# Graph passes of a GNN kernel: at most two gathers in flight in place of a stop at every twelfth

## Chip, cores and metric

One core of a Trainium2 chip runs the whole program. The metric is the device time of one execution in microseconds. The kernel before takes 5799.0 us, the median of three runs (5791.4 to 5812.16).

## What is computed

A block on 6250 nodes of 256 features, with 106,250 edges (each of 50,000 drawn pairs in both directions, and a loop at each node), sorted by target:

```
x = x + hypergraph_conv_twice(layernorm(x))        # the four graph passes
x = x + lstm_with_attention(layernorm(x))
x = x + graph_attention(layernorm(x))
x = x + mixture_of_experts(layernorm(x))

def _hypergraph_conv(x, hei, W, b, ...):
    xw = x @ W.T
    edge_feat = b_inv[:, None] * segment_sum(xw[src], he)
    out = d_inv[:, None] * segment_sum(edge_feat[he], src)
    return out + b
```

The two convolutions make four passes, each a segment sum of rows over all edges, divided by the count: s1 and s2 are the first convolution, s3 and s4 the second. The matrices W and the biases are applied to the outputs of passes, not of edges.

## The kernel before

Each pass is one call of `stage_row_pass` (lines 332 to 1178); the profile's lines of that function are shared by all four. The edges stand in 832 tiles of 128, 8 tiles (`JT`) to a group, 104 groups. A pass handles its edges in two ways. The first 50 groups go to "D" items, 24 windows of 128 target nodes: the table of rows lies on the chip (`both_halves`), a matrix of edge counts in bf16 is loaded from memory by SyncE in chunks of 224 KB, seven to a window (line 527), ScalarE widens a chunk (line 660), and TensorE multiplies it with the table, 49 matmuls of 512 columns for a window (line 1120). The other 54 groups (`GS`) are "G" items: POOL gathers the rows of 128 edges with one indirect DMA of 128 KB (line 557), eight to a group, and TensorE sums them with one-hot matrices (line 1102), with one more matmul to carry over the target that the group shares with the one before it (line 1085). ScalarE copies each sum out of PSUM, VectorE divides and, by the pass, adds, bends or normalises, TensorE turns the result (lines 1043 and 1051), ScalarE stores it.

The gathered rows lie in a ring of three groups (R = 3). `order_of_items` puts the items in one order that all engines follow. In s2 to s4 the G items lie between the D items, two or three to each. s1 builds the matrix of counts: it gathers and sums the groups 0 to 23 first, POOL then scatters the counts (line 574), and the groups 24 to 53 are mixed with the last seven windows; this second part of s1 is called s1b here.

POOL's queue in a pass: one gather of a single tile (`prime`, line 582), and then the groups in order. Ahead of a group POOL waits until PE is through with the group three places earlier (`wait_for_item`). From group 1 (in s1: group 25) on, `paced(j)` holds, and at every twelfth gather (`BURST`) POOL also waits until the gather before it has landed. One semaphore for each place of the ring (`rows_in`) counts the landings, 16 for a gather; PE waits for all eight of a group on it.

Of the kernel before, what the change touches and what calls it, by code (L numbers as in the profile page):

```python
# [29 lines left out]
JT = 8  # L30
# [30 lines left out]
CR = 5  # L61
WR = 5
LONG = 16
BURST = 12
XT_PARTS = 5


# [264 lines left out]
def stage_row_pass(nc, cst, name, kind, table, to, both, acc, acc_counts, degrees=None, w_from=None, bias_from=None, own=None,  # L332
# [9 lines left out]
    R, OG, LA, LAG = 3, 3, 2, 3  # L342
# [14 lines left out]
    with ExitStack() as ctx:  # L357
# [43 lines left out]
        if builds:  # L401
# [14 lines left out]
            at = CR * BG * P // 2 + BG * P + 2 * P  # L416
# [8 lines left out]
        def sems(names, used=True):  # L425
            return [m.sem(f"{name}_{n}") if used else None for n in names.split()]

        rows_in = sems("rows_in0 rows_in1 rows_in2")
        item_done, prime_in, w_in = sems("item_done prime_in w_in")
        x_in = [m.sem(f"{name}_x_in{g}") for g in range(NG)]  # L430
        a_in = [m.sem(f"{name}_a_in{g}") for g in range(CR)]
# [46 lines left out]
        def wait_for_item(eng, i):  # L478

            eng.wait_ge(item_done, done[i + 1])  # L480

        def wait_for_row_of(eng, i):
            what, k = items[i]
# [57 lines left out]
        @block.gpsimd  # L541
        def _(pool):
            def paced(j):

                return j > (FIRST_G if builds else 0)

            def gather(j):
                if j >= R:
                    wait_for_item(pool, at_g[j - R] if opens_next(j - R) else at_g[j - R + 1])
                if builds and j == FIRST_G:  # L550
                    wait_for_item(pool, at_d[LONG - 1])
                for k in range(JT):
                    t = (G0 + j) * JT + k
                    before = j * JT + k - 1
                    if paced(j) and (before + 1) % BURST == 0:
                        pool.wait_ge(rows_in[before // JT % R], 16 * JT * (before // JT // R) + 16 * (before % JT + 1))
                    pool.indirect_dma_start(rows[:, j % R, k, 0:D], None, table[0:NP_, :],  # L557
                                            bass.IndirectOffsetOnAxis(cst["ids"][:, t:t + 1], 0)
                                            ).then_inc(rows_in[j % R], 16)

            def freed_by(q):

                return (RELEASED[q - 2] if q > 1 else 0), RELEASED[q - 1]

            def heard_behind(q, w):
                first, end = freed_by(q)
                return QT * (w - first + 1) // (end - first) - 1

            def scatter(q):
                pool.wait_ge(placed, 1)  # L570
                for p in range(q + 1):
                    pool.wait_ge(zero_in[p], 16 * (ZEROED[p] - (ZEROED[p - 1] if p else 0)))
                for k in range(QT):
                    pool.indirect_dma_start(cst["counted_flat"], bass.IndirectOffsetOnAxis(place[:, q, k:k + 1], 0),  # L574
                                            times_out[:, q, k:k + 1], None, bounds_check=(DW << 20) - 1, oob_is_err=False
                                            ).then_inc(scattered[q], 16)
                    if q:
                        for w in range(*freed_by(q)):
                            if k == heard_behind(q, w):
                                wait_for_item(pool, at_d[w])  # L580

            pool.indirect_dma_start(prime[:, 0:D], None, table[0:NP_, :],
                                    bass.IndirectOffsetOnAxis(cst["ids"][:, G0 * JT - 1:G0 * JT], 0)
                                    ).then_inc(prime_in, 16)
            for j in range(FIRST_G if builds else GS):
                gather(j)
            if builds:
                for q in range(QS):
                    scatter(q)
                for j in range(FIRST_G, GS):  # L590
                    gather(j)
# [129 lines left out]
        def _(dve):  # L721
# [217 lines left out]
            def tiles_alone():  # L939
# [10 lines left out]
                        dve.wait_ge(a_in[n], 32)  # L950
                dve.wait_ge(prime_in, 16)
                for r in range(R):
                    dve.wait_ge(rows_in[r], 16 * JT)
                dve.wait_ge(halved, NG)
                if makes:
                    dve.wait_ge(w_in, 16 if bias_from is None else 32)
# [70 lines left out]
        def _(pe):  # L1027
# [43 lines left out]
            def groups_of_tiles():  # L1071
                pe.wait_ge(cleared, 4 if counts else 3)
                if kind == "mid":
                    count_starts()
                if makes:
                    pe.wait_ge(w_in, 16 if bias_from is None else 32)

                def open_sum(j, i):
                    pe.wait_ge(onehot_ready, 2 * j + 2)
                    if i >= 4:  # L1080
                        pe.wait_ge(raw_ready, i - 3)
                    if j == 0:
                        pe.wait_ge(prime_in, 16)
                    frm = rows[:, (j - 1) % R, JT - 1] if j else prime
                    return pe.matmul(part[i % 4][:, 0:D + 1], sel[:, j % OG, :], frm[:, 0:D + 1], start=True, stop=False)  # L1085

                open_sum(0, at_g[0])
                for i in range(NI):
                    what, k = items[i]
                    follows_d = builds and i and items[i - 1][0] == "D"  # L1090
                    if what == "G":
                        if k and not opens_next(k - 1):
                            open_sum(k, i)
                        if builds and k == FIRST_G:
                            pe.wait_ge(cleared, 5)
                        pe.wait_ge(rows_in[k % R], 16 * JT * (k // R + 1))
                        for t in range(JT):
                            if t == JT // 2:
                                make_and_turn(i)
                            if t == JT - 1 and follows_d:  # L1100
                                column_of(i - 1)
                            ins = pe.matmul(part[i % 4][:, 0:D + 1], onehot[:, k % OG, t, :], rows[:, k % R, t, 0:D + 1],  # L1102
                                            start=False, stop=(t == JT - 1))
                        if opens_next(k):
                            ins = open_sum(k + 1, at_g[k + 1])
                        ins.then_inc(item_done, 1)
                    else:
                        if i >= 4:
                            pe.wait_ge(raw_ready, i - 3)
                        if k == 0:  # L1110
                            pe.wait_ge(lowered, NG)
                        for c in range(NG):
                            n = NG * k + c
                            pe.wait_ge(widened, n + 1)
                            if c == NG // 2:
                                make_and_turn(i)
                            if c == NG - 1 and follows_d:
                                column_of(i - 1)
                            for b in range(BG):
                                ins = pe.matmul(part[i % 4][:], chunk(n)[:, b * P:(b + 1) * P].bitcast(F32R),  # L1120
                                                both[:, c * BG + b].bitcast(F32R), start=(c == 0 and b == 0),
                                                stop=(c == NG - 1 and b == BG - 1))
                            if c == NG - WR - 1 and in_parts(i):
                                ins.then_inc(item_done, 1)
                        ins.then_inc(item_done, 1)
                for i in range(NI, NI + trailing):
                    make_and_turn(i)

            def tiles_alone():
# [23 lines left out]
                for i in range(NI):  # L1153
                    what, k = items[i]
                    if what == "G":
                        pe.wait_ge(rows_in[k % R], 16 * JT * (k // R + 1))
                    else:
                        pe.wait_ge(widened, NG * k + (WR if in_parts(i) else NG))
                    make_and_turn(i)
                    pe.wait_ge(copied, i + 1)  # L1160
                    if i >= 4:
                        pe.wait_ge(raw_ready, i - 3)
                    for h in range(2):
                        ins = pe.transpose(part[i % 4][:, h * P:(h + 1) * P], onehot[:, i % 2, h], cst["ident"][:])
                    if in_parts(i):
                        ins.then_inc(item_done, 1)
                        pe.wait_ge(widened, NG * k + NG)
                    q = block_if_wide(i)
                    pe.matmul(part[i % 4][:, D:D + 1], cst["ident"][:], degree[:, q:q + 1], start=True, stop=True
                              ).then_inc(item_done, 1)  # L1170
# [1937 lines left out]
```

## Time and profile before

| | |
|---|---|
| Median of three runs | 5799.0 us |
| The profiled execution, and its span | 5808.93 us, 5807.2 us |
| PE busy | 4221.7 us, 73% |
| POOL busy | 3361.7 us, 58% |
| DVE, ACT busy | 2695.0 us, 1517.2 us |
| Gathers of the passes | 1296 in s2 to s4, 432 in s1 |
| Granted clock of TensorE, mean | 0.852 |

The passes take the span from about 40 to 3300 us: s1 to 1240, s2 to 1930, s3 to 2600, s4 to 3300. The rest is the LSTM, attention and the experts. PE's busy time is no sign of the bound by itself: the passes hand work from POOL's gathers over PE to ScalarE and VectorE, and which engine is late is read from who waits for whom. "Issue" in a row means that the engine waited for nothing that the profile shows. The landing of a DMA is counted from the start of the instruction that issues it.

### The profile page before, as it was taken

What the parts mean: (1) busy time and instruction counts of PE and PEld (TensorE: products, weight loads), DVE (VectorE), ACT (ScalarE), POOL (GpSimd) and SP (SyncE); (2) the same over time, 40 slices, a digit from 0 to 9 for tenths busy, and PEclk for the clock granted to TensorE, in tenths of its full rate; (3) what the DMA queues carried; (4) which work ended last, traced back from release to release, by engine and by line L of the source; (5) the groups of instructions that cost most, each with busy time, mean ns of one, the idle gap of its engine ahead of it and who ended that gap; (6) DMA issues with size and microseconds to landing.
All of it is one profiled execution on the core that took longest, in us unless ns stands there. A gap on an engine that the chain in (4) does not pass through costs nothing. (4 is left out here: it accounts for less than half of the span.)

```text
span 5807.2 us, 71099 instructions
## 1 busy us (share of the span) xinstructions
PE 4221.7 (73%) x19994; PEld 3443.4 (59%) x19994; DVE 2695.0 (46%) x6935; ACT 1517.2 (26%) x3308; POOL 3361.7 (58%) x3423
## 2 busy tenths in 40 slices
PE   2515667758999588876888689996457666675598
PEld 2414446647778476665666589994344444444487
DVE  7713443333323212115555422226577777776444
ACT  1002222223333233222333344333311111112243
POOL 4777776656666566656666301112577777773555
PEclk8867778879999799987989899998777878877699
DMA  7912224455555455546767503600655555554355
GB/s 272 300 36 61 73 73 142 137 166 160 170 166 171 151 171 172 167 141 209 210 202 211 182 28 100 177 0 23 175 160 141 143 141 141 140 144 133 96 92 88
DMA packets 524369, 822.31 MB, mean 142 GB/s; under 512 B 92587, under 2 KB 428836, under 8 KB 520524
## 3 DMA queue, kind: packets, MB, share of 16 engines
q0 software_dynamic: 158784, 367.62, 24.4%
q1 hardware_dynamic: 269235, 331.42, 18.2%
q10 hardware_dynamic: 96056, 120.04, 6.3%
q8 instruction: 102, 1.67, 0.1%
q14 instruction: 192, 1.57, 0.1%
HBM read 658.73 MB, written 198.82 MB: 148 GB/s over the span
## 5 line engine op out<-in xcount | busy, mean ns | idle before, releaser
L557 POOL DMA_INDIRECT acc<-table,ids x1296 | 1263.8, 975 | 704.6 <-issue 366.9
L1102 PE MATMUL s_part<-acc 128*128 128x257 f32 x3456 | 980.5, 437 | 494.7 <-DMA acc<-table,ids 298.2
L1120 PE MATMUL s_part<-both_halves,s_ring 128*128 128x512 f32 x3598 | 920.9, 410 | 314.8 <-ACT s_ring L660 314.8
L1102 PEld LDWEIGHTS s_part<-acc 128*128 128x128 f32 x3456 | 740.3, 221 | 660.3 <-DMA acc<-table,ids 327.4
L1120 PEld LDWEIGHTS s_part<-both_halves,s_ring 128*128 128x128 f32 x3598 | 699.9, 197 | 474.6 <-issue 307.1
L1995 POOL DMA_INDIRECT at_rows<-h_t,ids x832 | 815.3, 980 | 262.2 <-issue 248.4
L660 ACT ACTIVATE s_ring<-acc 128x896 fp32r<-128x896 bf16 x514 | 455.6, 939 | 522.3 <-DMA acc<-counted 260.1
L2400 PE MATMUL at_part<-at_rows,at_onehot 128*128 128x264 f32 x1664 | 561.5, 463 | 4.0 <-DVE at_onehot L2217 4.0
L695 ACT ACTIVATE acc<-s_part 128x257 f32<-128x257 f32 (+1 forms) x312 | 138.9, 446 | 1582.9 <-PE s_part L1085 837.3
L557 POOL DMA_INDIRECT acc<-xn_d,ids x432 | 431.4, 999 | 182.3 <-issue 127.7
L574 POOL DMA_INDIRECT counted<-acc,s_place x416 | 425.4, 1023 | 126.8 <-issue 126.5
L1593 POOL COPY acc<-h 128x125 f32 x160 | 66.5, 427 | 587.7 <-DVE h L1621 587.7
L767 DVE TENSOR_TENSOR acc<-acc 128x256 f32<-128x256 f32 x96 | 41.0, 427 | 766.3 <-ACT acc L695 651.7
L2400 PEld LDWEIGHTS at_part<-at_rows,at_onehot 128*128 128x128 f32 x1664 | 343.4, 227 | 62.2 <-issue 12.1
L832 DVE TENSOR_TENSOR acc<-s_fixed,rel 128x1024 f32<-128x1024 f32 x216 | 263.8, 1222 | 145.1 <-ACT acc L695 140.4
L1120 PE MATMUL s_part<-both_halves,acc_counts 128*128 128x512 f32 x1106 | 283.4, 398 | 1.5 <-ACT acc_counts L660 1.5
L916 DVE TENSOR_TENSOR acc<-acc 128x896 f32<-128x896 bf16 (+1 forms) x144 | 158.4, 1100 | 267.1 <-DMA acc<-counted 249.6
L779 DVE TENSOR_SCALAR s_inv<-acc 128x1 f32<-128x1 f32 x216 | 33.0, 153 | 533.6 <-ACT acc L695 531.7
L2826 POOL DMA_INDIRECT out<-ex_y,ex_ids x112 | 180.4, 1611 | 163.5 <-DMA out<-ex_y,ex_ids 107.3
L2210 DVE TENSOR_TENSOR at_rows<-at_rows,at_ps_w 128x1024 f32<-128x1024 f32 x208 | 250.6, 1205 | 40.1 <-issue 39.6
L1120 PEld LDWEIGHTS s_part<-both_halves,acc_counts 128*128 128x128 f32 x1106 | 206.5, 189 | 45.9 <-ACT acc_counts L660 1.9
L1538 PE MATMUL sw_ps<-xs,wih 128*128 x1600 | 189.8, 278 | 1.2 <-PEq L1494 1.2
(424 smaller groups left out, 6567.6 us busy)
## 6 DMA issues: line engine op xcount, KB each, us to landing
acc<-counted SPq DMA_DIRECT2D x672, 224.0 KB, 3.7
xs_d<-blank SPq DMA_DIRECT2D x38, 1032.0 KB, 14.5
counted<-in_x ACTq DMA_DIRECT2D x24, 1568.0 KB, 11.2
table<-acc ACTq DMA_DIRECT2D x214, 128.0 KB, 2.6
acc<-table,ids POOLq DMA_INDIRECT x1299, 3.0
both_halves<-table SPq DMA_DIRECT2D x21, 896.0 KB, 12.9
ex_x<-xs_d SPq DMA_DIRECT2D x60, 258.0 KB, 3.3
at_rows<-h_t,ids POOLq DMA_INDIRECT x832
```

Of the source, the lines that this page charges most:

```text
L557: pool.indirect_dma_start(rows[:, j % R, k, 0:D], None, table[0:NP_, :], bass.IndirectOffsetOnAxis(cst["ids"][:, t:t + 1], 0)).then_inc(ro ...
L574: pool.indirect_dma_start(cst["counted_flat"], bass.IndirectOffsetOnAxis(place[:, q, k:k + 1], 0), times_out[:, q, k:k + 1], None, bounds_ ...
L660: act.activation(chunk(n).bitcast(F32R), staged[:, n % CR, :], ACT.Copy).then_inc(widened, 1)
L832: dve.tensor_tensor(onehot[:, j % OG], iota.unsqueeze(1).to_broadcast([P, JT, P]), cst["rel"][:, 1, JT * g:JT * g + JT].unsqueeze(2).to_br ...
L916: dve.tensor_tensor(sums, before, staged[:, n % CR, :], ALU.add).then_inc(a_summed, 2 if c == 1 else 1)
L1102: ins = pe.matmul(part[i % 4][:, 0:D + 1], onehot[:, k % OG, t, :], rows[:, k % R, t, 0:D + 1], start=False, stop=(t == JT - 1))
L1120: ins = pe.matmul(part[i % 4][:], chunk(n)[:, b * P:(b + 1) * P].bitcast(F32R), both[:, c * BG + b].bitcast(F32R), start=(c == 0 and b == ...
L1538: pe.matmul(ps[u][half][:, q * C:(q + 1) * C], wih[:, kk, col:col + P], xs[:, kk, bass.ds(step, 1), :].rearrange("p a c -> p (a c)"), star ...
L1995: pool.indirect_dma_start(rows[:, t % AHEAD, :], None, table, bass.IndirectOffsetOnAxis(cst["ids"][:, t:t + 1], 0)).then_inc(rows_in[t % A ...
L2210: dve.tensor_tensor(rv[:, :, 0:D].rearrange("p t (h d) -> p t h d", h=H8), rv[:, :, 0:D].rearrange("p t (h d) -> p t h d", h=H8), ps_w[:, ...
L2400: ins = pe.matmul(part[k][:, 0:W], onehot[:, t, :], row, start=(t % JT == 0), stop=False)
L2826: pool.indirect_dma_start(out, bass.IndirectOffsetOnAxis(ids[u][:, c:c + 1], 0), y[u][:, c, :], None, compute_op=ALU.add).then_inc(added[u ...
```

## The change

POOL no longer stops at every twelfth gather. Before each paced gather n it waits until gather n - 2 has landed, so that at most two are in flight, the new one among them. For the count to be exact, the even and the odd gathers of a group signal two semaphores: `rows_in` has a pair for each place of the ring, and PE waits for both halves (four gathers, 64, on each). The two gathers ahead of a group's own first ones are the last two of the group before. The order and number of gathers, the ring and everything else stay.

```diff
-BURST = 12
+IN_FLIGHT = 2
@@
-        rows_in = sems("rows_in0 rows_in1 rows_in2")
+        rows_in = [sems(f"even_in{r} odd_in{r}") for r in range(R)]
@@
+        def wait_for_rows(eng, j):
+            for half in rows_in[j % R]:
+                eng.wait_ge(half, 16 * (JT // 2) * (j // R + 1))
+
+        def wait_for_transfer(eng, at):
+
+            j, k = divmod(at, JT)
+            eng.wait_ge(rows_in[j % R][k % 2], 16 * (JT // 2) * (j // R) + 16 * (k // 2 + 1))
@@
                 for k in range(JT):
                     t = (G0 + j) * JT + k
-                    before = j * JT + k - 1
-                    if paced(j) and (before + 1) % BURST == 0:
-                        pool.wait_ge(rows_in[before // JT % R], 16 * JT * (before // JT // R) + 16 * (before % JT + 1))
+                    if paced(j):
+                        wait_for_transfer(pool, j * JT + k - IN_FLIGHT)
                     pool.indirect_dma_start(rows[:, j % R, k, 0:D], None, table[0:NP_, :],
                                             bass.IndirectOffsetOnAxis(cst["ids"][:, t:t + 1], 0)
-                                            ).then_inc(rows_in[j % R], 16)
+                                            ).then_inc(rows_in[j % R][k % 2], 16)
@@ PE, groups of tiles (the same on PE and VectorE in the case of one tile at a time)
-                        pe.wait_ge(rows_in[k % R], 16 * JT * (k // R + 1))
+                        wait_for_rows(pe, k)
```

## Rows read from the trace of the kernel before

**Rows 1.** Groups of POOL's instructions: busy us, mean ns | idle us before them, by releaser.

```profile
L557 POOL DMA_INDIRECT acc<-table,ids x1296 | 1263.8, 975 | 704.6 <-issue 366.9 <-DMA acc<-table,ids 317.8 <-PE s_part L1120 11.2
```

**Rows 2.** Stretches, first to last gather: s2, s3, s4, s1b; us, PE, PEld, DVE, ACT, POOL busy, clock, DMA.

```profile
1253.60:1899.40 645.80, 573.76 (x2518) 475.89 (x2518) 209.72 (x483) 227.35 (x393) 422.09 (x432) 0.94 0.57 178
1940.20:2582.60 642.40, 519.20 (x2083) 424.27 (x2083) 132.31 (x317) 186.82 (x248) 416.89 (x431) 0.89 0.56 173
2611.10:3287.60 676.50, 541.69 (x2229) 438.15 (x2229) 373.20 (x994) 215.88 (x395) 422.01 (x432) 0.89 0.70 209
868.90:1221.90 353.00, 270.71 (x1098) 221.67 (x1099) 133.66 (x289) 76.94 (x154) 229.92 (x239) 0.87 0.45 134
```

**Rows 3.** POOL's waits for its transfers, in s1b, s2, s3, s4: us, times, longest.

```profile
POOL acc L557 <- DMA acc<-xn_d,ids: 49.1, 18, 3.6
...
POOL acc L557 <- DMA acc<-table,ids: 101.3, 35, 6.7
...
POOL acc L557 <- DMA acc<-table,ids: 91.2, 31, 4.7
...
POOL acc L557 <- DMA acc<-table,ids: 125.4, 33, 6.1
```

**Rows 4.** POOL's waits for PE: first s1b, then s2 to s4 together.

```profile
POOL acc L557 <- PE s_part L1085: 5.5, 2, 2.9
...
POOL acc L557 <- PE s_part L1120: 11.2, 11, 3.0
POOL acc L557 <- PE s_part L1085: 8.7, 8, 3.8
```

**Rows 5.** PE's waits for the gathers, in s1b, s2, s3, s4.

```profile
PE s_part L1102 <- DMA acc<-xn_d,ids: 81.4, 18, 7.0
...
PE s_part L1102 <- DMA acc<-table,ids: 64.0, 18, 11.4
...
PE s_part L1102 <- DMA acc<-table,ids: 121.8, 24, 10.2
...
PE s_part L1102 <- DMA acc<-table,ids: 112.4, 25, 11.9
```

**Rows 6.** Timeline of POOL in s2, two stops: start us, us, instruction [idle before, releaser].

```profile
1507.71 0.95 POOL L557 DMA_INDIRECT acc<-table,ids  x1 [0.30 <-issue]
1511.24 0.95 POOL L557 DMA_INDIRECT acc<-table,ids  x1 [2.59 <-DMA acc<-table,ids]
...
1521.26 0.95 POOL L557 DMA_INDIRECT acc<-table,ids  x1 [0.30 <-PE s_part L1120]
...
1525.03 0.95 POOL L557 DMA_INDIRECT acc<-table,ids  x1 [0.30 <-issue]
1528.27 0.94 POOL L557 DMA_INDIRECT acc<-table,ids  x1 [2.29 <-DMA acc<-table,ids]
```

**Rows 7.** Line 557 in two windows of one gather: those at 1507.71 and 1525.03.

```profile
DMA to landing us min/median/max: 2.8/2.8/2.8
...
DMA to landing us min/median/max: 3.0/3.0/3.0
```

**Rows 8.** Line 557, all gathers of s2 and of s3.

```profile
DMA to landing us min/median/max: 2.6/3.0/7.3
...
DMA to landing us min/median/max: 2.7/2.9/7.0
```

**Rows 9.** DMA issues: queue, count, KB each, median us to landing.

```profile
acc<-counted SPq DMA_DIRECT2D x672, 224.0 KB, 3.7
...
xt_d<-acc ACTq DMA_DIRECT2D x78, 128.0 KB, 3.9
```

**Rows 10.** Line 557 in the opening of s2, 1253.6 to 1300 us.

```profile
DMA to landing us min/median/max: 3.7/5.7/7.3
```

**Rows 11.** Stretches of s1 before the mixed part, columns as in rows 2.

```profile
350.00:620.00 270.00, 96.86 (x371) 77.19 (x372) 66.70 (x84) 49.19 (x67) 207.33 (x206) 0.66 0.18 49
620.00:960.00 340.00, 218.67 (x872) 176.12 (x871) 135.09 (x208) 97.79 (x146) 250.34 (x245) 0.80 0.31 88
```

More of the change, by code:

```diff
@@ L952, in tiles_alone @@
                 for r in range(R):
-                    dve.wait_ge(rows_in[r], 16 * JT)
+                    wait_for_rows(dve, r)
                 dve.wait_ge(halved, NG)
@@ L1155, in tiles_alone @@
                     if what == "G":
-                        pe.wait_ge(rows_in[k % R], 16 * JT * (k // R + 1))
+                        wait_for_rows(pe, k)
                     else:
```

## Prediction

> **What bounds the kernel now.** I read the groups of instructions first, to see what the changed lines carry. Line 557 issues the gathers; the 1296 of s2 to s4 keep POOL busy for 1263.8 us, and it idles 704.6 us before them, 317.8 of these waiting for its own transfers [rows 1]. The reader is to ask whether POOL is late there, or only busy and idle beside something else. Three views answer it.
>
> First the stretches between the first and the last gather of each pass: 353.0 us in s1 (its second part, groups 24 to 53, the only ones of s1 that are paced), 645.8 in s2, 642.4 in s3 and 676.5 in s4 [rows 2]. Second, what POOL waits for in them. It waits for its own transfers 49.1, 101.3, 91.2 and 125.4 us [rows 3]. For PE, which frees the buffers, it waits 5.5 us in s1b and 11.2 + 8.7 in the other three, 25 in all [rows 4]. Third, what PE waits for: the gathers, 81.4, 64.0, 121.8 and 112.4 us [rows 5]. So POOL's chain of gathers sets the length of each pass: it hardly waits for its consumer, and its consumer waits for it. What lengthens the chain lengthens the pass, one for one; what shortens it can give back no more than PE's waits.
>
> The timeline of POOL shows how the chain is made [rows 6]. Between stops a gather starts every 1.25 us: 0.95 for the instruction and 0.30 to the next. Every twelfth waits for the one before it to land. Two stops are worked out: the gather at 1525.03 landed after 3.0 us [rows 7] and the next started 3.24 after it, so the restart takes about 0.25; the one at 1507.71 landed after 2.8 and the next started 3.53 after it, so the restart took about 0.75. The second stop is also the start of a group of eight, where an item wait comes with the transfer wait; that happens at every second stop. (Group starts without a stop cost nothing, as at 1521.26, 0.30.)
>
> **The change part by part.** *Removed:* the stops, 18 in s1b and 35, 31 and 33 in s2, s3 and s4 that the rows name. Their idle time is 2.73, 2.89, 2.94 and 3.80 us each [rows 3], of which 0.30 would stay. That frees 44 + 91 + 82 + 115 = 332 us of POOL.
>
> *Added:* before gather n a wait for gather n-2. A gather then starts at the later of 1.25 after its predecessor and landing of n-2 plus the restart. Even and odd gathers form two chains, each with the period landing + restart, so two gathers take landing + 0.25, and one in eight takes 0.50 more for the second wait of a group's start: landing + 0.375 on average for a pair. The wait costs nothing only where this is under 2.50, that is, where a gather lands within 2.12 us. The fastest of s2 landed after 2.6, the median after 3.0; in s3 2.7 and 2.9 [rows 8]. So the added wait ends last at practically every gather. Behind it on POOL are only the later gathers; who waits for those is PE, and behind PE the whole pass.
>
> The mean landing matters, not the median, since each late landing holds its chain. The stops sample it: landing = idle + 0.95 - restart (0.50 on average) = 3.18, 3.34, 3.39 and 4.25 us. With nothing else changed, the passes take (landing + 0.375) / 2 for each paced gather, of which there are 232 in s1b and 424 in each of the others, and 1.25 for the eight that go ahead unpaced: 422, 798, 808 and 991 us, which is +69, +152, +166 and +314, or +701 in all. That is the upper end. The lower end takes 2.7 us, about the fastest landing, for all: 367, 662, 662 and 662, or +14, +16, +20 and -15, +35 in all.
>
> Where between them? What makes a landing longer than 2.7 is other traffic: 672 loads of 224 KB by SyncE over the four passes and, in s4 alone, node loads and stores of 128 KB for each of its 78 items, of which the rows show one kind [rows 9]. Their number stays as it is while the pass gets longer, so a gather meets them less often. I therefore scale the part over 2.7 by old length over new length: 0.48 x 0.85, 0.64 x 0.83, 0.69 x 0.82 and 1.55 x 0.745 give landings of 3.11, 3.23, 3.27 and 3.86 and passes of 414, 774, 783 and 907 us: +61, +128, +141 and +230. For s4 I take +190, halfway between it and s3, since 33 stops with single waits up to 6.1 us are a thin sample. I do not count on a shorter landing from POOL's own smaller load: between stops only two or three gathers are in flight anyway (3.0 / 1.25 = 2.4), which is about what the change allows. The exception is the opening of a pass, where the table is loaded beside the gathers, the median landing is 5.7 us [rows 10] and so four or five are in flight (5.7 / 1.25). Fewer in flight should help there: I take 20 us off, over all passes. Sum: 61 + 128 + 141 + 190 - 20 = +500.
>
> The rows have landings of 2.6 us at best [rows 8]. The Trainium skill ("DMA: Bandwidth & Descriptors", "Anatomy of one DMA — SWDGE (gpsimd) path") puts such a transfer at a fixed 2.0 us and its bytes over 436 GB/s, 2.30 us for 128 KB as an estimate. By it a pair takes 2.68, a gather 1.34, and the sum would be -33 - 69 - 65 - 99 = -266 us; the trace disagrees by the 2.6 us, and the sum goes by the rows.
>
> *Edits at nothing.* The wide case (one tile at a time) doesn't run. PE waits for two semaphores per group in place of one; a satisfied wait is covered by its earlier matmuls, and where it isn't, PE is waiting for the same transfers. The unpaced part of s1, its scatters, and everything after 3300 us is untouched. The tail of a pass, from s2's last gather at 1899.4 to s3's first at 1940.2 [rows 2], is PE's work on what was gathered and the next pass's start; it stays.
>
> **Against which time.** The span is 5807.2 us and the profiled execution 5808.9; the median of the three runs is 5799.0, 9.9 less. 5799 + 500 gives 6299, and I forecast 6300 us.
>
> **The rivals.**
> *(B) Landings shorten more than thinning alone says.* Traffic and gathers collide less because neither piles up. With means of 2.95 in s1b, s2 and s3 and 3.3 in s4 the passes take 396, 715, 715 and 789: +43 + 69 + 73 + 113 = +298, 6097 us. For it: half the landings are at most 3.0. Against: the stops, which leave nothing in flight each time, still show means of 3.2 to 4.3.
> *(C) PE becomes the bound through its clock.* With more gaps the granted clock falls. In s2 PE is busy 573.8 us at a clock of 0.94 [rows 2]; it would need more than the 774 us of the forecast at a clock under 0.70. At 0.60 it needs 899 (s3 770 and s4 803, within their lengths), +125 on the forecast: 6425 us. For it: between 350 and 620 us, with PE busy 36%, the clock was 0.66. Against: between 620 and 960, busy 64%, it was 0.80 [rows 11], and PE would be busy over 70% here.
> *(D) The second wait costs its 0.50 at every gather*, if it is issued apart from the gather each time: 0.375 more on each of 752 pairs, +282: 6580 us. The stop at 1528.27, with one wait, restarts in 0.25 and speaks against it.
> *(E) Faster: the added wait is free and the stops are gone.* This needs a landing, with at most two in flight and no bursts, under the break-even of each pass, where (landing + 0.375) / 2 equals today's time per paced gather: 2.62 us in s2, 2.6 in s3, 2.7 in s4, 2.58 in s1b. Under 2.12 it gives all: 332 us on POOL, but limited by PE's waits to 44 + 64 + 82 + 112 = 302, 5497 us. Only the minima of [rows 8] touch the break-even. (By the 2.30 us that the Trainium skill's page gives, the time would be 5533 us.)
> *(F) No change,* because the wait doesn't do what it says. It names the semaphore of the parity of n-2 and the count that only this transfer completes, so at most one transfer is open on either semaphore, and the wait is exact. It would have to be filled early, and I find no way. Or PE's order hides it, which needs POOL to have waited for PE far more than 25 us.
>
> **How the numbers follow.** Forecast 0.69, with its own range 6180 to 6440; (B) 0.15; (C) 0.05; (D) 0.03; (E) 0.05; (F) 0.03. A measurement of this kernel tells about 0.3%, 17 us, from no change. Slower by more: 0.69 + 0.15 + 0.05 + 0.03 = 0.92; within: 0.03; faster: 0.05. The range reaches from inside (B), where the mean landing is about 2.85, to just over (C): 6020 to 6450. It leaves out (D), (E), (F) and the low part of (B), and the bounds +35 and +701 lie outside it, as each needs every gather at its extreme.
>
> **What the changed kernel's profile would show.** The waits: POOL for its own transfers 400-odd times in a pass in place of 35, some 0.8 to 1.1 us in the mean, and for PE nowhere. The timeline: gathers in pairs, about 3.3 to 3.6 us for two, the first of a group 0.5 later. The stretches from first to last gather: 414, 774, 783 and 860 to 900 us. PE's waits for gathers up by about as much as each pass grows, its clock lower than 0.89 to 0.94. Everything after the passes as long as before. It is wrong if pairs take 3.0 us or less, if POOL's waits name PE, or if the mean landing under the new wait differs much from 3.1 to 3.9 us.

## The result, and the profile after

The changed kernel takes 6243.67 us (median of 8 runs, 6226.43 to 6252.91), beside 5803.65 us for the kernel before on the same chip (8 runs, 5791.4 to 5816.89). The ratio is 1.0757 with a 95% interval of 1.074 to 1.0774: 440 us slower. The forecast was 6300 us, +500, in a range of 6020 to 6450.

The page of the changed kernel, its busy times, clock and the groups that answer to [rows 1]. The gathers are now line 565, their matmuls line 1110:

```profile
span 6249.7 us, 71436 instructions
...
PE 4306.5 (69%) x19994; PEld 3499.9 (56%) x19994; DVE 2693.5 (43%) x6935; ACT 1516.1 (24%) x3308; POOL 3354.8 (54%) x3423
...
L565 POOL DMA_INDIRECT acc<-table,ids x1296 | 1251.2, 965 | 1111.7 <-DMA acc<-table,ids 1022.4
L1110 PE MATMUL s_part<-acc 128*128 128x257 f32 x3456 | 1056.4, 463 | 891.4 <-DMA acc<-table,ids 663.0
```

POOL does as much work as before (1251.2 us for the gathers, before 1263.8). Its wait for its own transfers went from 317.8 to 1022.4 us, and the "issue" idle time (366.9 us) is mostly inside that now, since most starts are a wait's end. The net idle time ahead of the gathers of s2 to s4 grew by 1111.7 - 704.6 = 407 us.

The stretches from first to last gather, s1b, s2, s3 and s4 in this order, with the columns of [rows 2] (length, busy times of PE, PEld, DVE, ACT and POOL, clock, DMA share, GB/s):

```profile
869.90:1277.10 407.20, 288.10 (x1099) 232.53 (x1099) 134.44 (x294) 77.87 (x157) 232.39 (x240) 0.83 0.39 116
1306.40:2073.00 766.60, 604.89 (x2518) 495.33 (x2518) 209.33 (x485) 227.33 (x393) 416.35 (x431) 0.89 0.49 150
2112.80:2873.80 761.00, 536.95 (x2083) 436.01 (x2083) 134.15 (x320) 187.43 (x249) 415.79 (x432) 0.84 0.48 147
2901.10:3732.50 831.40, 550.78 (x2229) 446.94 (x2229) 373.40 (x1000) 214.94 (x397) 416.10 (x431) 0.81 0.58 170
```

They are 54, 121, 119 and 155 us longer than in [rows 2], 449 in all, and the span is 442.5 us longer. So the whole loss, within 6 us, lies between the first and the last gather of the paced stretches. The clock fell from 0.94 to 0.89 in s2 and from 0.89 to 0.81 in s4, and PE had room for it: it was busiest in s2, 605 of 767 us.

POOL's and PE's waits in s2 and s4 (us, times, longest), which answer to [rows 3], [rows 4] and [rows 5]:

```profile
POOL acc L565 <- DMA acc<-table,ids: 318.3, 358, 3.9
POOL acc L565 <- issue: 29.0, 71, 2.6
POOL acc L565 <- PE s_part L1128: 3.3, 3, 1.2
...
PE s_part L1110 <- DMA acc<-table,ids: 148.5, 30, 17.5
...
POOL acc L565 <- DMA acc<-table,ids: 388.9, 368, 3.8
POOL acc L565 <- issue: 26.8, 64, 2.2
...
PE s_part L1110 <- DMA acc<-table,ids: 273.3, 31, 17.1
```

In s2 358 of 432 gathers wait for an earlier transfer, 0.89 us each, where 35 did, 2.89 us each. PE's wait for the gathers went from 64.0 to 148.5 us in s2 and from 112.4 to 273.3 in s4. POOL waits for PE 3.3 us in s2 and nowhere in s4.

The timeline of POOL in s2, in the columns of [rows 6]. The gather at 1653.00 is the first of a group:

```profile
1650.62 0.94 POOL L565 DMA_INDIRECT acc<-table,ids  x1 [0.63 <-DMA acc<-table,ids]
1653.00 0.95 POOL L565 DMA_INDIRECT acc<-table,ids  x1 [1.43 <-DMA acc<-table,ids]
1654.25 0.95 POOL L565 DMA_INDIRECT acc<-table,ids  x1 [0.30 <-issue]
1655.93 0.94 POOL L565 DMA_INDIRECT acc<-table,ids  x1 [0.74 <-DMA acc<-table,ids]
1657.33 0.95 POOL L565 DMA_INDIRECT acc<-table,ids  x1 [0.45 <-DMA acc<-table,ids]
1658.96 0.95 POOL L565 DMA_INDIRECT acc<-table,ids  x1 [0.68 <-DMA acc<-table,ids]
```

The two chains are to be seen. From 1654.25 to 1657.33, and from 1655.93 to 1658.96, two gathers take 3.08 and 3.03 us, where they took 2.50. These are pairs without a late landing: over s2 after its opening the median pair takes 3.24 us and the mean one 3.53, where the prediction had 3.3 to 3.6 as its sign. The landings of s2, of s3, and of the opening of s2, beside [rows 8] and [rows 10]:

```profile
DMA to landing us min/median/max: 2.7/2.8/7.2
...
DMA to landing us min/median/max: 2.7/2.8/7.5
...
DMA to landing us min/median/max: 3.0/5.6/7.2
```

The minimum stayed within 0.1 us, the medians of the passes fell by 0.1 to 0.2, and the one of the opening hardly moved. The mean over the trace's landing records, which the length of a pass goes by, is 3.22 us in s2 and 3.19 in s3, after 3.39 and 3.35. (These records cover every gather of s2 and s3; of s4 they cover half, with a mean of 3.62 us, and in the kernel before none.) The same records give the restart: a gather starts 0.26 us after the landing that releases it, and 0.76 us after it where it is the first of a group.

### The profile page after: what moved, and what is told of

Its sections match the earlier page's. It is cut to its first block and busy times, and to the rows that moved or that the text cites. A ratio compares the mean times of both kernels' runs of the same rounds, so it can differ in the third digit from the quotient of the medians.

```text
span 6249.7 us, 71436 instructions
## 1 busy us (share of the span) xinstructions
PE 4306.5 (69%) x19994; PEld 3499.9 (56%) x19994; DVE 2693.5 (43%) x6935; ACT 1516.1 (24%) x3308; POOL 3354.8 (54%) x3423
## 5 line engine op out<-in xcount | busy, mean ns | idle before, releaser
L565 POOL DMA_INDIRECT acc<-table,ids x1296 | 1251.2, 965 | 1111.7 <-DMA acc<-table,ids 1022.4
L1110 PE MATMUL s_part<-acc 128*128 128x257 f32 x3456 | 1056.4, 463 | 891.4 <-DMA acc<-table,ids 663.0
L1110 PEld LDWEIGHTS s_part<-acc 128*128 128x128 f32 x3456 | 787.7, 236 | 1081.4 <-issue 848.0
```

## The experiments

**How many in flight.** Three, four, and no limit, four executions each, and one in flight, a single execution. The edit for three, against the changed kernel; for four `IN_FLIGHT` is 4:

```diff
-IN_FLIGHT = 2
+IN_FLIGHT = 3
+WAYS = 4
-        rows_in = [sems(f"even_in{r} odd_in{r}") for r in range(R)]
+        rows_in = [sems(" ".join(f"in{r}_{u}" for u in range(WAYS))) for r in range(R)]
@@ (and in the waits and the signal k % WAYS, k // WAYS, JT // WAYS in place of k % 2, k // 2, JT // 2)
```

> The changed kernel with at most three gathers in flight in place of two (a wait before every gather as there, for the one three places earlier; four semaphores for each place of the ring, so that the counts stay exact). Theory (each gather is held by the landing of an earlier one): three gathers take landing + 0.26 + 0.19 = about 3.65 us, 1.22 each, under the 1.25 us at which POOL can issue, so the wait binds only at late landings. s2 about 590 us from first to last gather (before 646, changed 767), s3 580, s4 620, s1b 315, and 5570 us in all, faster than both. Rival 1 (a wait at every gather and the split semaphores cost, whatever they wait for): as the changed kernel, 6240. Rival 2 (the stops of the kernel before keep gathers and loads apart, and without them everything collides): at or above 5800, with mean landings over 4 us.

Measured: 5706.39 us, ratio to before 0.983 (0.9811 to 0.9848). The stretches s1b, s2, s3, s4:

```profile
866.40:1193.10 326.70, 262.00 (x1096) 215.77 (x1097) 133.01 (x289) 76.82 (x154) 232.36 (x239) 0.89 0.49 145
1223.80:1833.50 609.70, 560.24 (x2518) 468.71 (x2518) 208.68 (x483) 227.38 (x393) 420.64 (x431) 0.95 0.61 188
1873.80:2480.20 606.40, 504.49 (x2083) 415.13 (x2083) 133.52 (x320) 187.03 (x249) 416.85 (x432) 0.92 0.60 184
2508.10:3190.20 682.10, 533.88 (x2229) 430.77 (x2229) 374.79 (x997) 216.18 (x397) 422.70 (x431) 0.90 0.70 207
```

Both rivals fall: with as many waits and more semaphores than the changed kernel it is 537 us faster than that, and 1.7% faster than the kernel before. The theory's size is off, 5706 in place of 5570. About half of that is in s4, 682 us where 620 was expected and 676.5 was the time before; s1b, s2 and s3 add 12, 20 and 26. In s4 POOL still waits for its transfers:

```profile
POOL acc L566 <- DMA acc<-table,ids: 167.3, 145, 3.2
```

I had put one landing of about 3.2 us in for all passes. The landing records, which cover 180 of the 432 gathers of s4 here, give a mean of 4.05 us, so that three gathers take 4.5 us and not 3.65. In s2 the mean (3.41) gives 1.29 us for a gather and the pass shows 1.41: a late landing holds its chain, and an early one gives nothing back below 1.25 (107 of the 432 gathers of s2 wait for a transfer, 0.77 us each). A mean serves well for two in flight, where five gathers in six are held, and gives too little for three.

> The same with four in flight. Theory: 10 to 20 us faster than with three, 5555 us, since only landings over about 4.7 us still bind. Rival 1: 6240. Rival 2: slower than with three, as four gathers queue in front of the loads.

Measured: 5593.9 us, ratio 0.9631 (0.9612 to 0.965), 112 us faster than with three, where 10 to 20 were expected; that a mean hides the late landings would explain it in the same way. The stretches are 309.1, 583.0, 571.8 and 638.7 us.

The third takes the wait out of the loop of gathers:

```diff
-                    if paced(j):
-                        wait_for_transfer(pool, j * JT + k - IN_FLIGHT)
```

> The changed kernel without any wait for transfers on POOL; the split semaphores and PE's two waits stay. Theory: as with four in flight, 5550 us, POOL at 1.25 us per gather outside the openings, held by PE in places. Rival 1: between 5550 and 5800, and well under the three and four in flight, since the waits are gone. Rival 2: 5800 or more, landings over 4 us in the mean, loads of counts landing later than 3.6 us, ScalarE waiting for them.

Measured: 5566.55 us, ratio 0.9586 (0.9564 to 0.9608), the fastest of all. The stretches, and then the waits of POOL for PE and of PE in s4:

```profile
870.50:1175.60 305.10, 254.54 (x1099) 211.51 (x1099) 133.74 (x289) 76.94 (x154) 227.70 (x239) 0.91 0.52 155
1204.70:1787.10 582.40, 546.54 (x2479) 460.24 (x2480) 204.70 (x471) 221.24 (x383) 420.50 (x432) 0.96 0.64 196
1828.70:2380.40 551.70, 487.47 (x2083) 403.04 (x2083) 133.28 (x320) 187.08 (x249) 420.27 (x432) 0.95 0.65 202
2409.40:3040.50 631.10, 522.48 (x2188) 424.92 (x2189) 362.30 (x969) 209.84 (x383) 423.77 (x431) 0.91 0.73 221
```

```profile
POOL acc L563 <- PE s_part L1091: 80.2, 19, 7.4
...
PE s_part L1126 <- ACT s_ring L666: 38.6, 15, 5.7
PE s_part L1108 <- DMA acc<-table,ids: 26.2, 5, 8.7
...
ACT acc L617 <- DMA xt_d<-acc: 124.8, 24, 6.7
```

The stops of the kernel before protect nothing that costs time: without them landings rise (3.5 us in the mean in s2, 3.6 in s3, 4.4 in s4, where half, all and a third of the gathers have records), POOL goes on issuing all the same, and PE waits for the gathers less (26.2 us in s4, before 112.4). What ends last changes. In s3, after its opening, POOL issues a gather every 1.25 us and waits for nothing. In s4 PE is behind: POOL waits 80.2 us for it. PE waits for ScalarE (`s_ring`) 38.6 us (before 14.7), and ScalarE waits 124.8 us for its stores of `xt_d` (before 66.3). That these stores are what holds s4 is my reading of the chain of waits, and no run tests it. Of the 115 us that its stops held s4 gives back 45.

```diff
-IN_FLIGHT = 2
+IN_FLIGHT = 1
```

> The changed kernel with one gather in flight: each waits for the one before it. Theory: a gather takes landing + 0.26 + 0.06. With landings as now (3.1 us in s1b, 3.2 in s2 and s3, 3.6 in s4), less thinning, 3.3 us each: s2 about 1400 us from first to last gather, in all about 8600 us. If a landing gets shorter with fewer gathers in flight, down to 2.75, a gather takes 3.07, s2 1320 us and 8250 in all. Rival 1 (the waits themselves cost): 6240, as with two.

Measured: 8423.7 us, in one execution. The stretches are 747.0, 1381.0, 1382.9 and 1426.4 us, and POOL's timeline in s2 is a row of single landings:

```profile
2302.14 0.94 POOL L565 DMA_INDIRECT acc<-table,ids  x1 [2.06 <-DMA acc<-table,ids]
2305.10 0.94 POOL L565 DMA_INDIRECT acc<-table,ids  x1 [2.02 <-DMA acc<-table,ids]
2308.11 0.95 POOL L565 DMA_INDIRECT acc<-table,ids  x1 [2.06 <-DMA acc<-table,ids]
```

A gather takes 3.0 us here and 3.2 in the mean of the pass, landing and restart. The time lies between the two sizes that the theory gave, 8250 and 8600: the mean landing over s2 is 2.96 us, not 3.2 and not 2.75.

**Only the place of the waits, with the semaphores of the changed kernel.**

```diff
-                    if paced(j):
-                        wait_for_transfer(pool, j * JT + k - IN_FLIGHT)
+                    if paced(j) and (j * JT + k) % 12 == 0:
+                        wait_for_transfer(pool, j * JT + k - 1)
```

> The changed kernel with the stop at every twelfth gather put back in place of the wait before each; the even and odd semaphores and PE's two waits for a group stay. Theory (only the place of the waits counts): the time of the kernel before, 5806 us, s2 646 us from first to last gather. Rival 1 (splitting the semaphores and waiting twice on PE cost part of the loss): 5850 to 6000.

Measured: 5795.13 us beside 5805.01, ratio 0.9989 (0.9979 to 0.9998); the stretches are 347.9, 647.2, 647.0 and 672.5 us. The two semaphores and PE's second wait cost nothing, so the 440 us come from where POOL waits.

**What a wait beside another costs.**

```diff
                     if paced(j):
+                        if k:
+                            pool.wait_ge(prime_in, 16)
                         wait_for_transfer(pool, j * JT + k - IN_FLIGHT)
```

> The changed kernel with one more wait before each paced gather but the first of a group, on a semaphore that has long had its value (that of the single gather at the pass's start). Theory: a wait that comes beside another costs a restart of 0.76 in place of 0.26 us, as at the group starts, so each pair of gathers takes about 0.37 us more: s1b +43, s2, s3 and s4 +75 each, 6510 us in all. Rival (a wait that is met costs nothing, and the 0.76 at group starts has another cause): 6244.

Measured: 6521.12 us, ratio to before 1.124 (1.1214 to 1.1267), 277 us over the changed kernel. The stretches:

```profile
870.20:1318.20 448.00, 288.68 (x1099) 233.21 (x1099) 133.26 (x294) 77.89 (x157) 232.82 (x239) 0.80 0.35 106
1346.80:2189.80 843.00, 624.23 (x2518) 508.98 (x2518) 209.86 (x485) 227.29 (x393) 417.49 (x432) 0.85 0.45 136
2228.70:3071.50 842.80, 543.74 (x2083) 440.65 (x2083) 132.21 (x320) 187.39 (x249) 415.91 (x432) 0.80 0.43 132
3099.60:4006.50 906.90, 556.31 (x2229) 451.29 (x2229) 374.27 (x1006) 214.47 (x397) 418.81 (x432) 0.78 0.53 156
```

They are 41, 76, 82 and 76 us longer than the changed kernel's, beside 43 and three times 75 expected. A wait that has long been met costs POOL half a microsecond when it stands beside one that binds; some 300 gathers of s2 besides the first of a group restart 0.76 us after the landing here. This is the 0.76 us at the first gather of a group, and the price of rival (D), which the change escapes because seven gathers in eight carry one wait. The trace of the changed kernel shows what differs there: at the start of the group above, the wait for the transfer is an instruction of its own (0.02 us, at 1652.26, just behind the landing), and the gather, which carries the other wait, starts at 1653.00. Whether it is the place of the binding wait or the number of waits that costs, no run separates.

**What makes a landing late.** SyncE's loads of counts are cut from 896 to 16 columns from the sixth of a pass on. The sums of the D items are then wrong; every instruction stays.

```diff
-                sp.dma_start(staged[:, n % CR, :], counted[win, :, c * BG * P:(c + 1) * BG * P]).then_inc(a_in[n % CR], 16)
+                cols = BG * P if n < CR else 16
+                sp.dma_start(staged[:, n % CR, 0:cols], counted[win, :, c * BG * P:c * BG * P + cols]
+                             ).then_inc(a_in[n % CR], 16)
```

> The changed kernel with SyncE's loads of counts cut from 896 to 16 columns, from the sixth of a pass on (the sums of the D items are not the reference's; all instructions stay). Theory (landings are over 2.7 us because the gathers meet these loads, and each meeting is paid in full with two in flight): mean landing after the opening of s2 and s3 from 3.13 down to 2.75 to 2.85, the passes to about 695 us from 761 and 767, s4 to 770 from 831 (its node loads and stores stay), s1b to 375 from 407, in all about 6010 us. Rival (two gathers queue behind each other, the loads hardly matter): landings over 3.0, s2 over 740 us, 6180 or more.

Measured: 6046.07 us in one execution, 198 under the changed kernel. The stretches of s2, s3 and s4, and then the landings of s2 after its opening, in the changed kernel and here:

```profile
1288.70:2004.80 716.10, 590.23 (x2518) 484.92 (x2518) 209.87 (x485) 227.31 (x393) 416.30 (x432) 0.91 0.38 109
2043.90:2749.00 705.10, 542.10 (x2083) 439.37 (x2083) 133.02 (x320) 187.38 (x249) 412.61 (x431) 0.86 0.37 106
2777.30:3527.10 749.80, 553.07 (x2229) 448.91 (x2229) 374.08 (x1002) 214.69 (x397) 417.27 (x432) 0.84 0.50 140
```

```profile
DMA to landing us min/median/max: 2.7/2.8/5.6
...
DMA to landing us min/median/max: 2.7/2.8/5.0
```

The minimum and the median stay; what goes are the late landings. Those over 4 us are 11% of the records of s2 after its opening in the changed kernel, and 1% here. The mean falls from 3.13 to 2.85 us in s2 and from 3.12 to 2.84 in s3, with two in flight all the same. So most of what a landing has over 2.7 us there comes from meeting the loads of counts. s2 and s3 were expected at 695 and came to 716 and 705, as the first 48 gathers take 84 to 89 us here too: the loading of the table was left as it is. s1b came to 390.2 (375 expected) and s4 to 749.8 (770 expected).

## Why the prediction was right, and where it wasn't

- *POOL's chain sets the passes.* Held in this direction. The loss lies all in the four stretches, 449 us. In s2 PE waits 85 us more for the gathers and is 31 busier, beside 121 of the pass; in s4 161 and 9 beside 155. Rival (C), PE as the bound through its clock, did not come: the clock stayed at 0.81 or more, s2 would have needed less than 0.70, and POOL hardly waits for PE.
- *The added wait binds at practically every gather, landing plus restart.* Held in the main, but "400-odd times in a pass" was too many: 358 of 432 in s2 and 368 in s4, and the others start without waiting for a transfer. The mean over all is what the sum used, and it holds. Restarts of 0.26 and 0.76 were read as 0.25 and 0.75 from two stops, and (landing + 0.375) / 2 with the measured 3.13 us gives 1.75 us for a gather of s2 after the opening; the pass shows 675.8 / 384 = 1.76.
- *The mean landing, scaled for a longer pass.* Right in kind; its size was off in two terms. In s2 the step gave 3.23 us and the records show 3.22 over the whole pass (3.13 after the opening), and +128 stood beside +121. In s1b it was +61 beside +54. It was too long in s3 (3.27 beside 3.19, +141 beside +119) and in s4 (+190 beside +155; the pass's length answers to about 3.50 us, and the term stood for 3.66). In s3 the stops had given 3.39 us where the landing records of the kernel before have 3.35, which is less than half of the error in the landing; the rest is the scaling, which took off too little. For s4 the trace of before has no landing records, so the 4.25 us of its 33 stops can't be tested, and the two causes can't be told apart. The +190 is not halfway either: between +230 and the +141 of s3 lies +186, and a landing halfway between 3.86 and 3.27 gives +169.
- *"Fewer in flight should help there: I take 20 us off, over all passes."* This step failed: the openings got longer. For the first 48 gathers of s2, s3 and s4 the forecast's formula gives 82, 83 and 91 us, 256 in all, and the step made 236 of that; they take 90.8, 86.5 and 88.0, 265 in all, after 82.8, 78.0 and 80.1. The median landing in the opening of s2 is 5.6 us after 5.7, but 8 of its 20 gathers are the unpaced ones; from the ninth on the mean is 4.8 us after 5.5, and 5.0 with one in flight (six gathers). So at most a small part of it comes from POOL's own gathers standing in line. What makes the rest was not tested. The trace offers two candidates: the table's load beside the gathers, and the issuing instruction, which is part of a landing and took up to 2.63 us here in place of 0.95, while VectorE worked on `both_halves`:

```profile
1337.06 2.63 POOL L565 DMA_INDIRECT acc<-table,ids  x1 [2.58 <-DMA acc<-table,ids]
...
1336.84 2.03 DVE L912 TENSOR_TENSOR both_halves<-both_halves 128x1792 fp32r<-128x1792 f32 x1 [0.67 <-ACT both_halves L681]
```

  It does so before the change too (up to 2.78 us). With two in flight such a landing is paid in full, whereas more in flight covered part of it. The forecast is closer than its steps for this reason, and that is luck: its terms for the passes add up to 520 where 449 was measured, and the 20 us taken off, for openings that took 9 more than the formula gave, brought the forecast nearer.
- *"I do not count on a shorter landing from POOL's own smaller load."* Nearly right. Mean landings of s2 after the opening are 2.88, 3.13, 3.32 and 3.37 us with one, two, three and any number in flight (of the last, half of the gathers have records), while a gather starts every 3.20, 1.76, 1.39 and 1.34 us. If only the number of meetings counted, the part over 2.7 us would go as one over the spacing, and one in flight would have 0.58 x 1.47 / 3.2 = 0.27, by the 3.28 us and the spacing of 1.47 of the kernel before, where 0.18 is measured. Two would have 0.48, where 0.43 is measured. The rest may be the gathers' own number; no run separates these.
- *Rival (B)*, landings near 2.95, needed more relief than there was. *(E)*, faster, needed 2.6 us (in s4 2.77 by the prediction's formula, where it says 2.7): no kernel shows a mean under 2.8, even with one in flight. By an estimate from the Trainium skill's figures ("DMA: Bandwidth & Descriptors", "Anatomy of one DMA — SWDGE (gpsimd) path"), 2.30 us, the change would have gained 266 us; the fastest landing in every trace here is 2.6 or 2.7 us. *(F)* fell with the result.
- *"What shortens it can give back no more than PE's waits."* The kernel without pacing tests this: the stretches shrink by 48, 63, 91 and 45 us, and PE's waits had been 81, 64, 122 and 112. The bound holds, and s2 reaches it. The others give back less: in s3 POOL's own 1.25 us for a gather is the floor, and in s4 PE is behind first.

## What to carry to other kernels

A limit of n transfers in flight costs little only while n issue intervals are longer than a landing with its restart, late landings included; here, with 1.25 us and mean landings of 3 to 4.4 us, four were nearly free and two made most gathers wait. A stop at every twelfth looks cruder and is cheaper: it pays a landing once in twelve, and lets the other eleven overlap even the slow ones. And before a limit is tuned, take it away once: here none at all was 4.1% faster than the kernel before.

## What had not been expected of the hardware

A second wait ahead of a gather, though long met, makes POOL restart 0.50 us later after the one that binds: 277 us over some 1300 gathers that got one, half of the 0.50 for each, as two chains share it. The prediction had read this from two stops; that it holds throughout, and for each of the two waits seen beside it (`item_done`, `prime_in`), is new. Landings of a gather of 128 KB rise only from 2.9 to 3.4 us in s2 after its opening between one in flight and no limit, at a DMA share from 0.27 to 0.64, and the median landing of the loads of 224 KB beside them stayed within 3.1 to 3.9 us. And in the opening of s2 the median landing is 5.6 us with two in flight and 5.7 with bursts of twelve or no limit, though 20, 24 and 30 gathers start within 46 us there, so that about 2.5, 3 and 3.7 are in flight (an estimate: their number times the median, over the time). Finally, POOL's issuing instruction, 0.95 us almost everywhere, took up to 2.8 us beside VectorE's subtractions of 128 x 1792 elements in `both_halves` (2.02 us each): 22 of the 31 gathers that met one in the changed kernel took over 1.1 us, and 7 of the 238 that met the 1.2 us operations of line 840.
